# Four of sixteen activation tiles: turned by TensorE instead of VectorE, low part subtracted by TensorE instead of GpSimd

**Trace summary.** The page is one execution under the profiler, slowest core; times in us unless marked ns, Lnnn a source line. Parts: engine busy times, 40 slices in busy tenths (PEclk is TensorE's granted clock), DMA queues, the critical chain, the costliest instruction groups (busy, mean ns, idle before and its releaser), DMA issues.

```text
span 240.6 us, 2595 instructions
## 1 busy us (share of the span) xinstructions
PE 205.3 (85%) x896; PEld 165.3 (69%) x896; DVE 151.3 (63%) x255; ACT 95.5 (40%) x104; POOL 66.9 (28%) x41
## 2 busy tenths in 40 slices
PE   0770181986699999999999999999999999999993
PEld 0410160765488888888888888888888888888893
DVE  0988876999917855775577557764866488521110
ACT  3659536885416603650464046405530453000000
POOL 1079969899960004000400040004000300000000
PEclk9999997797979999999999999999999999999999
DMA  5990886999100444523004446320044440000455
GB/s 127 225 201 20 211 211 174 238 228 218 30 3 1 87 87 89 111 65 87 3 0 87 87 90 110 97 55 0 4 87 87 87 90 0 0 0 20 96 119 116
DMA packets 47100, 21.96 MB, mean 91 GB/s; under 512 B 37744, under 2 KB 45936, under 8 KB 47088
## 3 DMA queue, kind: packets, MB, share of 16 engines
q1 hardware_dynamic: 44768, 21.51, 40.0%
q10 hardware_dynamic: 2320, 0.30, 0.8%
HBM read 13.41 MB, written 8.39 MB: 91 GB/s over the span
## 4 chain that ended last, share of the span: by engine, by line
PE 73%; POOL 8%; DVE 8%; issue 4%; DMA 3%; ACT 1%; SPq 1%; DVEq 0%; POOLq 0%
PE acc L268 22%; PE acc L270 21%; PE acc L269 21%; POOL xl L614 6%; DVE v L480 3%; DVE osb L462 3%; PE acc L252 2%; DMA un<-in_L_cond_lora_A_dram 2%; PE acc L231 2%; DMA un<-in_L_cond_weight_dram 1%; POOL at L633 1%; PE acc L241 1%; PE acc L240 1%; ACT xh L318 1%; PE acc L284 1%
## 5 line engine op out<-in xcount | busy, mean ns | idle before, releaser
L268 PE MATMUL acc<-xh,wh 128*128 128x512 f32 x248 | 101.4, 409 | 11.3 <-DVE wl L497 7.0
L269 PE MATMUL acc<-xl,wh 128*128 128x512 f32 x248 | 99.1, 399 | 0.0
L270 PE MATMUL acc<-xh,wl 128*128 128x512 f32 x248 | 98.9, 399 | 0.0
L480 DVE COPY_PREDICATED v<-masks,acc 128x512 f32<-128x512 int32 x112 | 74.2, 722 | 1.8 <-ACT masks L327 1.1
L336 ACT ACTIVATE masks<-un,nthr 128x1024 f32<-128x1024 f32 x49 | 55.8, 1152 | 24.9 <-DVE v L480 23.8
L268 PEld LDWEIGHTS acc<-xh,wh 128*128 128x128 f32 x248 | 48.3, 195 | 22.2 <-issue 8.2
L270 PEld LDWEIGHTS acc<-xh,wl 128*128 128x128 f32 x248 | 48.1, 194 | 10.6
L269 PEld LDWEIGHTS acc<-xl,wh 128*128 128x128 f32 x248 | 48.5, 195 | 9.7
L515 DVE STREAM_TRANSPOSE osb<-acc 128x512 f32<-128x512 f32 x31 | 22.2, 715 | 51.8 <-PE acc L270 51.7
L608 POOL TENSOR_TENSOR un<-un,rscale 128x1024 f32<-128x1024 f32 x7 | 13.3, 1899 | 103.9 <-DVE un L470 103.9
L614 POOL TENSOR_TENSOR xl<-osb,xh 128x1024 fp32r<-128x1024 f32 x16 | 37.9, 2388 | 3.9 <-ACT xh L318 3.6
(11 more groups left out here) (58 smaller groups left out, 75.1 us busy)
## 6 DMA issues: line engine op xcount, KB each, us to landing
out_dram<-osb SPq DMA_DIRECT2D x60, 128.0 KB, 2.5
xraw<-in_x_dram SPq DMA_DIRECT2D x44, 128.0 KB, 3.6
un<-in_L_cond_weight_dram SPq DMA_DIRECT2D x32, 128.0 KB, 3.3
osb<-in_x_dram SPq DMA_DIRECT2D x20, 128.0 KB, 3.5
un<-in_L_cond_lora_A_dram SPq DMA_DIRECT2D x2, 256.0 KB, 4.3
v<-in_L_cond_lora_B_dram SPq DMA_DIRECT2D x4, 64.0 KB, 2.6
out_dram<-osb SPq DMA_DIRECT2D x4, 64.0 KB, 2.0
out_dram<-osb ACTq DMA_DIRECT2D x4, 64.0 KB, 2.2
```

Of the source, the lines that this page charges most:

```text
L268: nc.tensor.matmul(acc[:, n % 2, :], wh[:, j % 2, k, :], xh[:, k, toks], start=k == 0, stop=False)
L269: nc.tensor.matmul(acc[:, n % 2, :], wh[:, j % 2, k, :], xl[:, k, toks], start=False, stop=False)
L270: last = nc.tensor.matmul(acc[:, n % 2, :], wl[:, j % 2, k, :], xh[:, k, toks], start=False, stop=k == KT - 1)
L480: nc.vector.copy_predicated(v_half(j, h), m.bitcast(I32), codes[:, k + 1, j, :, h].unsqueeze(2).unsqueeze(3) .to_broadcast([P, NA, KH, Q]) ...
```

**Starting point.**

| what | before |
|---|---|
| time, median of 3 runs | 242.35 us (242.22 to 243.75) |
| the profiled execution: its time, its span | 242.38 us, 240.6 us |
| TensorE matmul (PE) busy | 205.3 us, 85% of the span |
| VectorE (DVE) busy | 151.3 us, 63% |
| ScalarE (ACT) busy | 95.5 us, 40% |
| GpSimd (POOL) busy | 66.9 us, 28% |
| mean granted clock of TensorE | 0.971 |

**Task.**

```python
def _L0_cond_ref(x, weight, scale_log, codebook, lora_A, lora_B):
    lora_delta = lora_B @ lora_A * (LORA_ALPHA / LORA_RANK)
    cb = codebook / jnp.clip(jnp.max(jnp.abs(codebook)), 1e-08)
    scale = jnp.exp(scale_log)
    wg = (weight + lora_delta).reshape(O, I // GROUP, GROUP)
    normalized = wg / scale
    thresholds = (cb[:-1] + cb[1:]) * 0.5
    idx = jnp.searchsorted(thresholds, normalized, side='left')
    quantized = cb[idx]
    w = jax.lax.stop_gradient(quantized - normalized) + normalized
    w_q = (w * scale).reshape(O, I)
    w_eff = w_q + lora_delta
    return x @ w_eff.T
x = x + _L0_cond_ref(x, weight, scale_log, condB_codebook, lora_A, lora_B)
```

**Patch.** Tiles 0, 1, 4 and 5 are loaded in their natural layout, one transfer each. GpSimd copies their columns into the order of the contraction (`order`), TensorE turns them half a tile at a time into a PSUM bank (`turn_x`), ScalarE copies the half out as the high part (`x_high`), TensorE adds the high part times minus the identity to what is in the bank (`subtract_xh`), and ScalarE copies what is left as the low part (`x_low`). The other twelve tiles go the old way. With this, the order of the pieces on each engine changes, and so do the order of the loads and the place of block 1's first steps; on TensorE the cells now stand behind the last of the four tiles. Two small staging areas change places (`araw`, `small`). The diff, without declarations:

```diff
@@ -42,11 +42,16 @@
...
+    BY_PE = (0, 1, 4, 5)
+    BY_DVE = tuple(n for n in range(NX) if n not in BY_PE)
...
+    xn = x.rearrange("a b i -> (a b) i").rearrange("(n p) i -> n p i", p=P)
...
@@ -131,6 +140,14 @@
 
             return v[:, j % 2, KH * P * h:KH * P * (h + 1)].rearrange("p (k a d) -> p a k d", k=KH, a=NA)
 
+        def tiles_before(n):
+
+            return len([t for t in BY_DVE if t < n]), len([t for t in BY_PE if t < n])
+
+        def x_half_bank(n, h):
+
+            return h if n < 2 else BANK_D + 2 + h
+
...
+
+        def x_loaded(n):
+
+            return 16 * sum(1 if t in BY_PE else NA for t in range(n % XRING, n + 1, XRING))
 
         def xT(n):
 
@@ -168,10 +189,6 @@
         @block.sync
         def _(sp):
             def load_w(j):
-                if j == 1:
-
-                    sp.wait_ge(s_al, 1)
-                    sp.wait_ge(s_delta, 2)
                 if j >= 2:
 
                     sp.wait_ge(s_mask, masks_before(j - 2, TH - 1, 1))
@@ -179,8 +196,14 @@
                     sp.dma_start(un[Q * q:Q * (q + 1), j % 2, :], wt[j, q]).then_inc(s_w[j % 2], 16)
 
             def load_x(n):
-                if n >= XRING:
-                    sp.wait_ge(s_xT, n - XRING + 1)
+                before = n - XRING
+                if before in BY_DVE:
+                    sp.wait_ge(s_xT, tiles_before(before + 1)[0])
+                if before in BY_PE:
+                    sp.wait_ge(s_order, tiles_before(before + 1)[1])
+                if n in BY_PE:
+                    sp.dma_start(x_slot(n).rearrange("p t i -> p (t i)"), xn[n]).then_inc(s_x[n % XRING], 16)
+                    return
                 for a in range(NA):
                     sp.dma_start(x_slot(n)[Q * a:Q * (a + 1), :, :], xt[n, a]).then_inc(s_x[n % XRING], 16)
 
@@ -195,10 +218,10 @@
             for n in range(2):
                 sp.dma_start(araw[R * n:R * (n + 1), :], lora_a).then_inc(s_a, 16)
             load_w(0)
-            for n in range(4):
+            for n in range(7):
                 load_x(n)
             load_w(1)
-            for n in range(4, 10):
+            for n in range(7, 10):
                 load_x(n)
             load_w(2)
             for n in range(10, NX):
@@ -252,15 +275,35 @@
                     last = nc.tensor.transpose(acc[:, BANK_W, P * k:P * (k + 1)], v[:, j % 2, P * (KH * h + k):P * (KH * h + k + 1)], ident[:, :])
                 last.then_inc(s_wT, 1)
 
+            def turn_x(n, h):
+                pe.wait_ge(s_order, tiles_before(n + 1)[1])
+                if n < 2:
+
+                    pe.wait_ge(s_bh, NJ // JB)
+                if n % 2:
+
+                    pe.wait_ge(s_pl, 2 * BY_PE.index(n) + h - 1)
+                for k in range(KH):
+
+                    last = nc.tensor.matmul(acc[:, x_half_bank(n, h), P * k:P * (k + 1)],
+                                            xT(n)[:, P * (KH * h + k):P * (KH * h + k + 1)], ident[:, :],
+                                            start=k == 0, stop=k == KH - 1, is_transpose=True)
+                last.then_inc(s_pT, 1)
+
+            def subtract_xh(n, h):
+                pe.wait_ge(s_minus, 1)
+                pe.wait_ge(s_ph, 2 * BY_PE.index(n) + h + 1)
+                nc.tensor.matmul(acc[:, x_half_bank(n, h), :], minus[:, :], xh[:, KH * h:KH * (h + 1), P * n:P * (n + 1)],
+                                 start=False, stop=True, skip_group_check=True).then_inc(s_pd, 1)
+
             def cell_half(j, c, h):
                 n = NC * j + c
                 if h == 0 and n >= 2:
                     pe.wait_ge(s_evac, n - 1)
-                if h == 0 and n == 0:
-
-                    pe.wait_ge(s_bh, NJ // JB)
                 if h == 0 and j == 0:
-                    pe.wait_ge(s_xl, XC * (c + 1))
+                    by_dve, by_pe = tiles_before(XC * (c + 1))
+                    pe.wait_ge(s_xl, by_dve)
+                    pe.wait_ge(s_pl, 2 * by_pe)
                 if c == 0:
                     pe.wait_ge(s_wl, 2 * j + h + 1)
                 for k in range(KH * h, KH * (h + 1)):
@@ -287,8 +330,16 @@
             pe.wait_ge(s_a, 32)
             pe.wait_ge(s_bf, 1)
             low_rank_first(0)
+            for n in BY_PE:
+                for h in range(2):
+                    turn_x(n, h)
+                for h in range(2):
+                    subtract_xh(n, h)
+                if n == 1:
+                    turn_weight(0, 0)
+
+            pe.wait_ge(s_pl, 2 * len(BY_PE))
             low_rank_first(1)
-            turn_weight(0, 0)
             for j in range(NJ):
                 for c in range(NC if j < NJ - 1 else NC - 1):
                     if c == NC - 1 and j + 1 < NJ:
@@ -314,7 +365,7 @@
                 act.dma_start(logs[Q * q:Q * (q + 1), :, :], st[q]).then_inc(s_log, 16)
 
             def x_hi(n):
-                act.wait_ge(s_xT, n + 1)
+                act.wait_ge(s_xT, BY_DVE.index(n) + 1)
                 nc.scalar.copy(xh[:, :, P * n:P * (n + 1)], xT(n).rearrange("p (k t) -> p k t", k=KT)
                                ).then_inc(s_xh, 1)
 
@@ -335,6 +386,16 @@
                 act.wait_ge(s_pick, HALVES + max(0, 2 * (m - 1)))
                 nc.scalar.activation(masks[:, m % 2, :], un[:, j % 2, :], ACT.Relu,
                                      bias=nthr[:, k:k + 1]).then_inc(s_mask, 1)
+
+            def x_high(n, h):
+                act.wait_ge(s_pT, 2 * BY_PE.index(n) + h + 1)
+                nc.scalar.copy(xh[:, KH * h:KH * (h + 1), P * n:P * (n + 1)],
+                               acc[:, x_half_bank(n, h), :].rearrange("p (k t) -> p k t", k=KH)).then_inc(s_ph, 1)
+
+            def x_low(n, h):
+                act.wait_ge(s_pd, 2 * BY_PE.index(n) + h + 1)
+                nc.scalar.copy(xl[:, KH * h:KH * (h + 1), P * n:P * (n + 1)],
+                               acc[:, x_half_bank(n, h), :].rearrange("p (k t) -> p k t", k=KH)).then_inc(s_pl, 1)
 
             def w_hi(j, h):
                 act.wait_ge(s_wT, 2 * j + h + 1)
@@ -362,22 +423,42 @@
             act.wait_ge(s_const, 1)
             nc.scalar.copy(bl[R:2 * R, :, :].rearrange("r j (n e) -> r (j n) e", e=R),
                            ident[R:2 * R, 0:R].unsqueeze(1).to_broadcast([R, NJ * P // R, R])).then_inc(s_bl, 1)
-            x_hi(0)
+            nc.scalar.mul(minus[:, :], ident[:, :], -1.0).then_inc(s_minus, 1)
             act.wait_ge(s_nthr, 1)
-            X_AT = {(0, 2): 1, (0, 4): 2, (0, 6): 3, (1, 4): 4, (1, 6): 5}
-            for h in range(2):
-                for k in range(TH):
-                    first_mask(h, k)
-                    if (h, k) == (1, 1):
-                        w_hi(0, 0)
-                    if (h, k) in X_AT:
-                        x_hi(X_AT[(h, k)])
+            def x_pair(part, n):
+                for h in range(2):
+                    part(n, h)
+
+            for k in range(3):
+                first_mask(0, k)
+            x_pair(x_high, 0)
+            first_mask(0, 3)
+            x_pair(x_low, 0)
+            first_mask(0, 4)
+            x_hi(2)
+            first_mask(0, 5)
+            x_pair(x_high, 1)
+            first_mask(0, 6)
+            x_pair(x_low, 1)
+            first_mask(1, 0)
+            x_hi(3)
+            first_mask(1, 1)
+            w_hi(0, 0)
+            first_mask(1, 2)
+            x_pair(x_high, 4)
+            first_mask(1, 3)
+            x_pair(x_low, 4)
+            first_mask(1, 4)
+            x_pair(x_high, 5)
+            first_mask(1, 5)
+            x_pair(x_low, 5)
+            first_mask(1, 6)
             x_hi(6)
+            x_hi(7)
             w_hi(0, 1)
             for k in range(TH):
                 mask(1, k)
-                x_hi(7 + k)
-            x_hi(NX - 2)
+                x_hi(8 + k)
             x_hi(NX - 1)
             for j in range(1, NJ):
                 for h in range(2):
@@ -456,9 +537,12 @@
                 nc.vector.tensor_scalar(nthr[:, :], thr[:, :], -1.0, None, ALU.mult).then_inc(s_nthr, 1)
 
             def x_turn(n):
-                dve.wait_ge(s_x[n % XRING], 16 * NA * (n // XRING + 1))
-                if n >= 2:
-                    dve.wait_ge(s_xl, n - 1)
+                dve.wait_ge(s_x[n % XRING], x_loaded(n))
+
+                if n - 2 in BY_DVE:
+                    dve.wait_ge(s_xl, tiles_before(n - 1)[0])
+                if n - 2 in BY_PE:
+                    dve.wait_ge(s_pT, 2 * tiles_before(n - 1)[1])
                 nc.vector.transpose(xT(n), x_slot(n).rearrange("p t (k d) -> p k t d", d=Q)
                                     ).then_inc(s_xT, 1)
 
@@ -505,10 +589,10 @@
                     dve.wait_ge(s_bl, 2)
                 if n == 1:
 
-                    dve.wait_ge(s_xT, NX - 1)
+                    dve.wait_ge(s_xT, len(BY_DVE) - 1)
                 if n >= 2 and n < NC:
 
-                    dve.wait_ge(s_xl, NX - 3 + n)
+                    dve.wait_ge(s_xl, len(BY_DVE) - 3 + n)
                 if j >= PAIR and j % PAIR == 0:
```

(61 more changed lines are left out.)

**Outcome.** Change in run time: +5.5%.

| what | after |
|---|---|
| time, median of 4 runs | 255.76 us, beside 243.05 us for the kernel before on the same chip |
| ratio to before, with its 95% interval | 1.0546 (1.0467 to 1.0624) |
| the profiled execution: its span | 253.9 us (before 240.6 us) |
| VectorE busy, GpSimd busy | 147.4 us and 61.5 us (before 151.3 us and 66.9 us) |
| ScalarE busy, TensorE matmul busy | 99.6 us and 216.6 us (before 95.5 us and 205.3 us) |

What follows compares the result with a forecast made beforehand. The prediction took the end to be set by when the last activation tile's low part is ready: 242.35 us before, + 8 first delay, + 9.6 ring, - 1 GpSimd lag = 259 us, 8 times in 10 between 252 and 265.

Steps and rivals of the forecast that it cites:

- TensorE is dense from the last low part on: Block 0's last cell began at 66.22 us, after the last low parts at 66.1 us; moving that moment moves the time equally.
- The ring: Block 1, four steps to tile 14: mask, two predicated copies, turn and high copy in series, 4.8 us each, adding 9.6 us.
- A delay of 8 us ahead of the ring: Block 1's first mask, at 40.42 us before, waits for net ScalarE copies and its normalisation, partly overlapped; estimated 8 us.
- its first half: ScalarE inside block 0's masks: sixteen half copies, 9.4 us, replace four high copies, 4.2 us; net 5 us more.
- The second half: Block 1's normalisation on GpSimd now stands behind the low parts of tiles 6 and 7, 4.8 us.
- GpSimd lags less at the end: GpSimd's smaller lag at the end of the lead-in returns about 1 us.
- Sum: 259 us: Whole kernel: 242.35 + 8 + 9.6 - 1 = 259 us; slower by over 1% given 0.89.
- The other side: Overlap with GpSimd's old lag lets its relief reach the end: 5 us back, 237 us; faster by over 1% given 0.06.

**Why the prediction was right on the direction and the main cause, and too high on the sum.**

The kernel became 12.7 us slower (ratio 1.0546), and the main cause is the order in which ScalarE and VectorE stand to each other in block 1. After the change, from tile 10 on, ScalarE makes mask k, then the high copy of tile 8+k, and VectorE turns tile 8+k only behind the predicated copies of mask k, so that the next mask waits for the whole round, a ring. The round took 4.63 us where the tiles had come every 2.56 us, four times up to tile 14: 8.3 us of the 12.6 us by which the last low part of the activations, and with it the last cell of block 0, came later (66.22 to 78.80 us). Opening this ring by moving the high copies behind the next mask, with all four tiles still turned by TensorE, took the kernel from 255.76 to 246.43 us. Putting such a ring into the kernel before, by VectorE's order alone, took that from 242.2 to 252.8 us.

The Trainium skill, in "Perfetto Trace Analysis", section "Tensor Engine Instruction (MATMUL, LD_WEIGHTS)", says of ScalarE, VectorE and GpSimd that they are strict FIFO. The trace agrees: ScalarE stood idle for 2.54 us ahead of tile 10's high copy, while the mask behind it could have run, as it did at once when the copy was moved behind it.

Point by point:

- *TensorE is dense from the last low part on, so what delays that delays the end.* Right: from the start of block 0's last cell to the end of the span it was 174.4 us before and 175.1 us after. The 0.7 us come from the clock: 5.3 us at a granted clock of 0.53 after, 3.3 us at 0.51 before.
- *The ring costs 4.8 us a step, against about 2.4 us, four times, 9.6 us.* Right in mechanism, a little too large: 4.63 against 2.56 us, 8.3 us. Each of the two steps was missed by less than 0.2 us.
- *A delay of 8 us ahead of the ring, from 5 us net of copies on ScalarE and from the normalisation behind two low parts.* It came to 4.4 us. This step failed on its first half, and it is where the sum went wrong. ScalarE did get some 4 us more work (eight pairs of half copies at about 1.07 us, for four high copies at 1.05 us), but before it had waited among block 0's masks, 2.39 and 2.95 us at a time, for TensorE and VectorE, and VectorE now had fewer turns between its copies; the last of these masks ended at 34.6 us after and 35.2 us before. So block 0's masks ended no later, though ScalarE's reserve there was used up (no wait over 0.3 us from 14.8 to 34.6 us). The second half was right in kind: block 1's first mask came 6.25 us later, behind its normalisation, which now stood behind the low parts of tiles 6 and 7. Of that, 4.4 us were left at tile 10: there were three masks up to it instead of four, as tile 7's copy now stood ahead of the first, and the copies of tiles 8 and 9 no longer waited.
- *GpSimd lags less at the end and returns 1 us.* Missed, it returned nothing: from the end of tile 14's high copy to the end of the last low part it was 4.85 us before and 4.80 us after.
- *Sum: 259 us.* The two delays came to 4.4 + 8.3 = 12.7 us instead of 17.6 us, and the time to 255.76 us. The 1 us taken off for GpSimd, which did not come, brought the sum nearer by luck.
- *The other side: GpSimd's relief reaches the end, 237 us.* It did not. GpSimd's busy time fell by 5.4 us, and it waited 21.8 us ahead of its low parts instead of 3.9 us.

The 4.4 us ahead of the ring have, in part, a cause that the prediction did not name as such: TensorE's product for block 1's low-rank term stood behind the four tiles, since two of them used its PSUM banks, and so GpSimd could not do block 1's first steps in its 6 us wait. Moving these steps on GpSimd and VectorE, with the product left where it was, gave nothing clear of the noise back (255.43 us with the ring, 245.96 us without). With the product itself ahead of the last two tiles, tile 10's high copy came 1.9 us earlier with the ring kept (253.27 us) and 1.7 us earlier with the ring opened (0.8 us in both where the steps alone had moved); that much of the 4.4 us is shown.

With the ring opened and the product moved, the kernel took 242.84 us, 1.0033 times before (1.0002 to 1.0065). So the four tiles can go the new way at next to no cost in time; this does not show that they save any, and block 0's last cell still began 2.2 us later than before (68.44 and 66.22 us). In the profiled execution TensorE's clock made up for that: it was granted in full from the start of that cell, while before it was at 0.51 for 3.3 us. Over the ten executions the time does not simply follow the clock (244.16 us at a mean of 0.971, 242.30 to 243.83 us at 0.977 to 0.979, 243.32 and 243.65 us at 0.984), so this account holds for the profiled one alone. With the ring opened but the product left in place (246.43 us) the profiled span was 3.3 us longer, of which 1.75 us are the later cell and nearly 1.6 us the clock. Even with the product moved, tile 10's high copy was 2.7 us later than before. Some of this is the experiment's own doing, since the product in its new place put off the turn of block 0's weight by 1.9 us and with it the low parts of tiles 6 and 7 by 2.6 us; a place for it that costs nothing was not tried, so the cause of the rest stays open.

**What to carry to other kernels.**

When two engines hand work back and forth, look which piece stands ahead of which on each of them: one step of skew (turn the tile ahead of the mask's copies, copy it behind the mask) decided here whether a round cost the longest engine's share (about 2.5 us) or the sum of all (4.63 us). Work that is added to an engine is to be set against that engine's waits in the same stretch before it is put into a sum. And moving work off the engines that seem to pace a stretch brings nothing while the order of what is left makes them wait: here GpSimd had 5.4 us less work, and its idle time ahead of the low parts grew from 3.9 to 21.8 us.

**What the runs showed of the hardware.**

- GpSimd's reordering copy of a tile (128x1024, float32, in runs of 32 columns) took 1.04 us, less than half of its subtraction on the same shape (2.38 us).
- ScalarE's two copies of half a tile out of PSUM, back to back, took 1.07 us together, as much as one copy of the whole tile out of SBUF (1.05 us), although one alone shows 0.59 us.
- The product for block 1's low-rank term (four matmul instructions of 64x512, float32) took 1.98 us at 34 us of the changed kernel, and 3.78 us at 24 us when it was moved ahead. The granted clock is recorded as 1.00 in both places. In the kernel before, too, matmuls of 512 columns start 0.43 us apart (30.98, 31.41, 31.84 us) in a stretch recorded at 1.00, the pace that later stretches have at 0.51 and 0.53. So in the first 35 us here the record of the clock alone does not tell at which pace matmuls ran; their distance does. The table by stretches of the kernel before (busy us and instructions of PE, PEld, DVE, ACT, POOL; then the granted clock, DMA share, GB/s):

```profile
30.00:35.00 5.00, 4.58 (x11) 3.65 (x12) 3.78 (x6) 2.10 (x3) 2.81 (x2) 1.00 0.91 212
```

- The Trainium skill, in "TensorE: Matmul & The Clock Gate", section "Wait — 56ns, not 53.3ns?", gives for back-to-back matmuls of 512 columns 426.7 ns from start to start at the lower clock and 215.7 ns at the higher. The trace agrees on the first (0.43 us); for the second it shows 0.23 us, and that is the figure to use for these matmuls.
